# GpSimd writes the ones, batch 0's keys of the second attention are made early, and a stacking transfer covers two chunks

**Profile.** How to read it: one execution, slowest core, us unless ns; L and a number is a source line. 1 busy time by engine, 2 the same in 40 slices (tenths; PEclk the granted TensorE clock), 3 DMA queues, 4 the chain that set the end, 5 groups by cost and what they waited for, 6 DMA issues and landing times.

```text
span 1239.8 us, 33856 instructions
## 1 busy us (share of the span) xinstructions
PE 1103.2 (89%) x13958; PEld 780.1 (63%) x13958; DVE 861.2 (69%) x1768; ACT 824.6 (67%) x1198; POOL 626.1 (50%) x566
## 2 busy tenths in 40 slices
PE   4599999999999995879998599999999999995644
PEld 2167777777777663348996277777777777774523
DVE  4677777777777757883115677777777777847567
ACT  2278888887888773634443288788887887774645
POOL 3757667776667502421112666677766677401400
PEclk9699999999999997878999699999999999996566
DMA  5854545445454330010113855454444445300000
GB/s 152 171 131 116 138 126 132 129 117 138 121 134 127 99 106 1 1 43 18 52 27 83 166 123 138 121 141 122 123 129 131 128 123 134 84 3 1 1 1 18
DMA packets 143467, 119.29 MB, mean 96 GB/s; under 512 B 47625, under 2 KB 128657, under 8 KB 143249
## 3 DMA queue, kind: packets, MB, share of 16 engines
q1 hardware_dynamic: 143312, 117.12, 37.1%
HBM read 34.70 MB, written 0.52 MB: 28 GB/s over the span
## 4 chain that ended last, share of the span: by engine, by line
PE 77%; DVE 10%; SPq 4%; ACT 2%; DMA 2%; issue 2%; POOL 1%; POOLq 0%; ACTq 0%; DVEq 0%
PE ps L440 18%; PE ps L414 16%; PE ps L428 15%; PE ps L394 7%; PE ps L388 5%; PE ps L1160 5%; PE ps L1148 3%; SPq L291 2%; DMA arena<-k_parts 2%; PE ps L455 1%; PE ps L862 1%; SPq L305 1%; ACT probs L588 1%; PE ps L377 1%; DVE arena L1482 1%
## 5 line engine op out<-in xcount | busy, mean ns | idle before, releaser
L669 DVE TENSOR_REDUCE row_max<-ps 128x1 f32<-128x401 f32 (+1 forms) x1024 | 577.1, 573 | 162.4 <-PE ps L414 140.6
L588 ACT ACTIVATE probs<-ps 128x1024 f32<-128x1024 f32 (+1 forms) x416 | 425.7, 1023 | 92.8 <-PE ps L428 82.8
L414 PE MATMUL ps<-arena,q_max 96*128 96x401 bf16 (+1 forms) x1024 | 349.2, 345 | 21.9 <-DMA arena<-k_parts 16.2
L440 PE MATMUL ps<-probs,v_sb 128*18 128x128 f32 x6656 | 263.2, 276 | 0.7 <-ACT probs L588 0.7
L428 PE MATMUL ps<-q_cur,arena 112*128 112x128 bf16 (+1 forms) x3328 | 256.4, 220 | 0.0
L428 PEld LDWEIGHTS ps<-q_cur,arena 112*128 112x128 bf16 (+1 forms) x3328 | 219.1, 99 | 37.0 <-issue 10.0
L764 POOL TENSOR_TENSOR k_rest<-k_rest,k_parts 128x512 f32<-128x512 f32 (+1 forms) x128 | 122.1, 954 | 169.9 <-ACT k_rest L572 168.9
L440 PEld LDWEIGHTS ps<-probs,v_sb 128*18 128x18 f32 x6656 | 146.6, 97 | 82.5 <-issue 71.5
L414 PEld LDWEIGHTS ps<-arena,q_max 96*128 96x128 bf16 x1024 | 101.9, 100 | 133.2 <-issue 106.8
L602 POOL TENSOR_TENSOR ctx_r<-ctxT,ctx_r 128x512 fp32r<-128x512 f32 x84 | 107.1, 1275 | 136.0 <-ACT ctx_r L596 136.0
L394 PE MATMUL ps<-w_v,ctxT 128*128 128x128 f32 (+1 forms) x832 | 130.1, 278 | 1.8 <-ACT v_sb L581 1.8
(11 more groups left out here) (239 smaller groups left out, 1090.0 us busy)
## 6 DMA issues: line engine op xcount, KB each, us to landing
arena<-k_parts SPq DMA_DIRECT2D x576, 128.0 KB, 2.7
ctxT<-in_ctx SPq DMA_DIRECT2D x96, 256.0 KB, 3.0
arena<-in_w SPq DMA_DIRECT2D x16, 256.0 KB, 2.8
arena<-k_parts SPq DMA_DIRECT2D x192, 16.2 KB, 1.9
q_compact<-q_parts SPq DMA_DIRECT2D x24, 128.0 KB, 2.4
arena<-in_ones SPq DMA_DIRECT2D x4, 400.2 KB, 9.9
ctxT<-in_ctx SPq DMA_DIRECT2D x32, 32.5 KB, 2.3
x_tok<-in_x SPq DMA_DIRECT2D x1, 512.0 KB, 4.0
```

The source lines that it names most:

```text
L414: nc.tensor.matmul(ps[:, max_bank(u, ahead), 0:n], q_max[b.par][:, p, :, :], k_stack[b.par][0:QROWS, p, c0:c0 + n], start=True, stop=True) ...
L440: last = nc.tensor.matmul(ps[32 * j:32 * j + VW, PVB, 128 * s:128 * s + 128], v_sb[b.par][0:KT[t], t, p, :], probs[0:KT[t], buf_of(b, t), ...
L588: nc.scalar.activation(probs[0:KT[t], buf_of(b, t), :].rearrange("k (a c) -> k a c", a=2), SC[buf_of(b, t)][0:KT[t], :, :], ACT.Exp).then_ ...
L669: nc.vector.tensor_reduce(row_max[:, j, p:p + 1], ps[:, max_bank(u, ahead), 0:MAX_PART[j][1]], axis=AX.X, op=ALU.max).then_inc(s_red, 1)
```

**Starting point.**

| What | Value |
|---|---|
| Time, median of 3 runs | 1238.59 us (1234.6 to 1243.39) |
| The profiled execution: time, span | 1241.69 us, 1239.8 us |
| TensorE (PE) matmul, busy | 1103.2 us, 89% of the span |
| VectorE (DVE), busy | 861.2 us, 69% |
| ScalarE (ACT), busy | 824.6 us, 67% |
| GpSimd (POOL), busy | 626.1 us, 50% |
| DMA moved | 119.29 MB, 96 GB/s over the span |
| Stacking DMAs (arena<-k_parts): 512 keys | 576 issues of 128.0 KB, 2.7 us to landing |
| Stacking DMAs: 65 keys | 192 issues of 16.2 KB, 1.9 us to landing |
| DMAs of the ones (arena<-in_ones) | 4 issues of 400.2 KB, 9.9 us to landing |
| Chain that ended last: PE, SyncE's issues (SPq), DMA | 77%, 4%, 2% of the span |

**Computes.**

```
x = x + cross_attention(keys = values = ctx[b] (1601 x 128), query = layernorm(x), 16 heads of 8)   # twice, own weights
    energy = (q @ k^T) / sqrt(8);  attn = softmax(energy);  out = (attn @ v) @ Wo + bo
x = x + linear_attention(layernorm(x))
x = x + sum over the 2 best of 8 experts of  w_e * (gelu(layernorm(x) @ W1[e] + b1[e]) @ W2[e] + b2[e])
```

**Patch.**

- The ones are written by GpSimd (memset) into each half of the arena: both halves first thing in the kernel; for the second attention one half during the first pair of experts, the other ahead of the attention's loop. The DMAs of the ones and their input are gone. In the experts' layer the tiles in the arena change places, so that the first half is free for batch 0's stack.
- Chunks 2 and 3 of the keys of batch 0 of the second attention are made during the second pair of experts, and both stacking groups of that batch are issued at the end of SyncE's loads for that pair.
- A stacking DMA covers two chunks: 1024 keys, or 577. Six issues for each group, two groups for each batch, with one semaphore a group.

```diff
@@ -161,9 +161,10 @@
             return arena[:, at:at + n]
 
 
-        d_first, d_proj, d_rest, d_ones = sem("d_first"), sem("d_proj"), sem("d_rest"), sem("d_ones")
+        d_first, d_proj, d_rest = sem("d_first"), sem("d_proj"), sem("d_rest")
+        s_ones = sem("s_ones")
         d_ctx = [[sem(f"d_ctx{n}_{j}") for j in range(NCH)] for n in range(2)]
-        d_kst = [[sem(f"d_kst{n}_{j}") for j in range(NCH)] for n in range(2)]
+        d_kst = [[sem(f"d_kst{n}_{g}") for g in range(NCH // 2)] for n in range(2)]
         d_out = sem("d_out")
         d_qc = [sem(f"d_qc{n}") for n in range(2)]
         d_exp = [sem(f"d_exp{n}") for n in range(2)]
@@ -281,42 +282,38 @@
             sp.dma_start(ctxT[b.par][:, c0:c0 + n],
                          rows.rearrange("(c k) -> c k", c=D)[:, c0:c0 + n]).then_inc(d_ctx[b.par][j], 16)
 
-        def sp_stack(sp, b, j, reader=None):
+        def sp_stack(sp, b, g, reader=None):
             if reader:
 
-                wait(sp, s_S, nth(13, reader, min(4 * j + 3, NKT - 1)))
-            wait(sp, s_k3, nth(4, b, j))
-            c0, n = CHUNK[j]
+                wait(sp, s_S, nth(13, reader, min(8 * g + 7, NKT - 1)))
+            wait(sp, s_k3, nth(4, b, 2 * g + 1))
+            c0, n = CHUNK[2 * g][0], CHUNK[2 * g][1] + CHUNK[2 * g + 1][1]
             for slot, part in enumerate(K_SLOT):
                 sp.dma_start(k_stack[b.par][slot:QROWS:SLOTS, :, c0:c0 + n],
-                             k_parts[:, part, c0:c0 + n]).then_inc(d_kst[b.par][j], 16)
+                             k_parts[:, part, c0:c0 + n]).then_inc(d_kst[b.par][g], 16)
 
         def sp_xattn(sp, L):
             b0 = Bt(L, 0, 0)
             sp.wait_ge(s_xnT, 2 * LN_OF[f"x{L}"] + 1)
-            chunk = 0
-            for g, ahead in ((0, 1), (1, NCH)):
-                for j in range(chunk, ahead):
-                    sp_stack(sp, b0, j)
-                chunk = ahead
+            for g in range(2):
+                if L == 0:
+                    sp_stack(sp, b0, g)
                 sp.wait_ge(s_qs, 2 * L + g + 1)
                 half = slice(NTOK // 2 * g, NTOK // 2 * g + NTOK // 2)
                 for slot, part in enumerate(Q_SLOT):
                     sp.dma_start(q_compact[slot:QROWS:SLOTS, :, half], q_parts[:, part, half]).then_inc(d_qc[g], 16)
             for j in range(NCH):
                 sp_ctx(sp, b0 + 2, j)
-            for n in range(2):
-                sp.dma_start(arena[QROWS:SROWS, n * HALF:n * HALF + HALF], a["ones"]).then_inc(d_ones, 16)
-            for j in range(NCH):
-                sp_stack(sp, b0 + 1, j)
+            for g in range(2):
+                sp_stack(sp, b0 + 1, g)
 
             def pair(b2, first, last):
                 for b in (b2, b2 + 1):
                     for j in range(NCH):
                         if (b + 3).exists():
                             sp_ctx(sp, b + 3, j)
-                        if (b + 2).exists():
-                            sp_stack(sp, b + 2, j, reader=b)
+                        if j % 2 and (b + 2).exists():
+                            sp_stack(sp, b + 2, j // 2, reader=b)
 
             batches(L, pair)
             if L == 0:
@@ -407,7 +404,7 @@
                 pe.wait_ge(s_qmax, nth(1, b))
                 wait(pe, s_mrow, nth(1, b - 1))
             if p == 0:
-                pe.wait_ge(d_kst[b.par][j], use(16 * SLOTS, b))
+                pe.wait_ge(d_kst[b.par][j // 2], use(16 * SLOTS, b))
             banks = 4 if ahead else 2
             if u >= banks:
                 pe.wait_ge(s_red, nth(UNITS, b, u - banks))
@@ -484,7 +481,7 @@
 
         def pe_xattn(pe, L):
             b0, after = Bt(L, 0, 0), AFTER[L]
-            pe_keys_ahead(pe, b0, range(1 + L, NCH))
+            pe_keys_ahead(pe, b0, range(NCH if L else 1, NCH))
             pe.wait_ge(s_qf, 2 * L + 2)
 
             nc.tensor.matmul(ps[:, MX, 0:D], b_v[L][:, 0:1].broadcast_to([128, 128]), w_o[L][:, :],
@@ -502,7 +499,7 @@
             pe_mrow(pe, b0)
             pe.wait_ge(s_kf, nth(4, b0 + 1, 3))
             pe.wait_ge(s_V, nth(4, b0, 3))
-            pe.wait_ge(d_ones, 32 * (L + 1))
+            pe.wait_ge(s_ones, 2 * L + 1)
             pe.wait_ge(s_wr, L + 1)
 
             def pair(b2, first, last):
@@ -514,6 +511,8 @@
 
 
 
+                    if first and b.off:
+                        pe.wait_ge(s_ones, 2 * L + 2)
                     for t in range(NKT):
                         maximum(t, 0)
                         if t == NKT - 1 and (b + 1).exists():
@@ -566,7 +565,7 @@
             c0, n = CHUNK[j]
             ac.wait_ge(s_K, nth(4, b, j))
             pb = b - 1
-            wait(ac, d_kst[pb.par][j], use(16 * SLOTS, pb))
+            wait(ac, d_kst[pb.par][j // 2], use(16 * SLOTS, pb))
             nc.scalar.activation(k_parts[:, 0, c0:c0 + n], ps[:, bank, 0:n], ACT.Identity, bias=b_k[b.L][:, 0:1])
             wait(ac, s_k3, nth(4, b, j - 2))
             nc.scalar.activation(k_rest[:, j % 2, 0:n], ps[:, bank, 0:n], ACT.Identity,
@@ -627,7 +626,7 @@
 
         def act_xattn(ac, L):
             b0, after = Bt(L, 0, 0), AFTER[L]
-            act_keys_ahead(ac, b0, range(1 + L, NCH))
+            act_keys_ahead(ac, b0, range(NCH if L else 1, NCH))
             act_keys_ahead(ac, b0 + 1, range(1))
             for j in range(NCH):
                 act_V(ac, b0, j, PVB + j % 2)
@@ -769,6 +768,11 @@
             nc.gpsimd.tensor_tensor(k_parts[:, 2, c0:c0 + n], rest, k_parts[:, 1, c0:c0 + n],
                                     ALU.subtract).then_inc(s_k3, 1)
 
+        def pool_ones(po, L, n):
+
+            nc.gpsimd.memset(arena[QROWS:SROWS, n * HALF:n * HALF + HALF], ONES_BF).then_inc(s_ones, 1)
+            po.wait_ge(s_ones, 2 * L + n + 1)
+
         def pool_q(po, b, dst):
 
             off = b.number * S
@@ -800,6 +804,9 @@
             pool_qmax(po, b0 + 1)
             for j in range(2):
                 pool_low(po, b0 + 2, j)
+            if L:
+                po.wait_ge(s_cl, nth_split(b0 + 2, 1))
+                pool_ones(po, L, 1)
 
             def pair(b2, first, last):
                 for b in (b2, b2 + 1):
@@ -1068,17 +1075,17 @@
             v.sem_inc(g_arena, 1)
 
 
-        w_1 = [carve(512 * n, HID) for n in range(2)]
-        w_2 = [carve(1024 + 512 * n, HID).rearrange("h (c f) -> h c f", c=HC) for n in range(2)]
-        hT = [carve(2048 + 2048 * n, 2048).rearrange("h (c n) -> h c n", c=HC) for n in range(2)]
+        w_1 = [carve(HALF + 512 * n, HID) for n in range(2)]
+        w_2 = [carve(HALF + 1024 + 512 * n, HID).rearrange("h (c f) -> h c f", c=HC) for n in range(2)]
+        hT = [carve(HALF + 2048 + 2048 * n, 2048).rearrange("h (c n) -> h c n", c=HC) for n in range(2)]
 
         free_r = ctx_r[:, :, :, :].rearrange("c s j n -> c (s j n)")
         x_r = free_r[:, 0:2 * NTOK].rearrange("c (s n) -> c s n", s=2)
         w_1r = [free_r[:, 2 * NTOK:2 * NTOK + 2 * HID].rearrange("c (s h) -> c s h", s=2), w_1r_odd[:, :, :]]
-        selT = carve(6144, NTOK)[0:E_, :]
-        g_logit, g_exp, g_prob, g_top = (carve(7168 + 64 * n, 64).rearrange("q (t e) -> q t e", e=E_) for n in range(4))
-        g_one = [carve(7424 + 8 * n, TILES) for n in range(4)]
-        g_more, g_tie, g_sum = (carve(7680 + 512 * n, 512).rearrange("q (t e f) -> q t e f", e=E_, f=E_) for n in range(3))
+        selT = carve(0, NTOK)[0:E_, :]
+        g_logit, g_exp, g_prob, g_top = (carve(1024 + 64 * n, 64).rearrange("q (t e) -> q t e", e=E_) for n in range(4))
+        g_one = [carve(1280 + 8 * n, TILES) for n in range(4)]
+        g_more, g_tie, g_sum = (carve(1536 + 512 * n, 512).rearrange("q (t e f) -> q t e f", e=E_, f=E_) for n in range(3))
         UP = 4
 
         def experts(body):
@@ -1103,6 +1110,10 @@
                         wait(sp, m_dn, i * 4 + (2 * n - 2))
                     sp.dma_start(w_2[n], at(flat2, start, D * HID).rearrange("(h c f) -> h c f", h=128, c=HC)).then_inc(d_exp[n], 16)
                     sp.dma_start(b_1[n][:, :], at(flatb, start_b, HID).rearrange("(h c) -> h c", c=HC)).then_inc(d_exp[n], 16)
+                if i == 1:
+                    sp.wait_ge(g_b2, 1)
+                    for g in range(2):
+                        sp_stack(sp, Bt(1, 0, 0), g)
             experts(pair)
 
 
@@ -1178,6 +1189,9 @@
                         last.then_inc(g_b2, 1)
                     if k or i:
                         down(i, k - 1)
+                    if k == 1 and i == 1:
+                        pe.wait_ge(m_y, 2)
+                        pe_keys_ahead(pe, Bt(1, 0, 0), range(2, NCH))
 
             experts(pair)
             down(E_ // 2 - 1, 3)
@@ -1205,6 +1219,8 @@
                     if k == 1 and i == 0:
                         ac.wait_ge(g_selTp, 1)
                         nc.scalar.activation(selT.rearrange("e (a n) -> e a n", a=2), ps[0:E_, 0:2, :], ACT.Copy).then_inc(g_selT, 1)
+                    if k == 1 and i == 1:
+                        act_keys_ahead(ac, Bt(1, 0, 0), range(2, NCH))
```

(11 more changed lines are left out.)

**Forecast.** It took TensorE as the limit inside the two attentions, except at the start of each. Its terms, -8 - 2.5 + 1 + 3, made about -6.5 us, hence 1232 us, with a range of 1224 to 1243 us.

**Effect.** New time over old: 1.0154, so slower.

| | before | after |
|---|---|---|
| Time, median (lowest to highest) | 1237.86 us (1234.6 to 1243.39), 4 runs | 1257.85 us (1254.44 to 1258.18), 4 runs |
| Ratio, 95% interval | | 1.0154 (1.0125 to 1.0182) |
| The profiled execution: time, span | 1241.69, 1239.8 us | 1254.44, 1252.6 us |

The kernel became 1.5% slower. The profiled execution of after is its fastest one, and that of before is one of its slower ones, so the two traces show 12.8 us of the 20 us between the medians; where the rest lies no trace shows.

What follows compares the result with a forecast made beforehand.

Steps and rivals of the forecast that it cites:

- the way to the other side: At each batch's start: a stacked pair landing half a microsecond late in each of 28 batches would make 1246 us.
- The start of the second attention: Reductions start 2.5 us earlier, the 7 us key wait goes, a microsecond of hand-over: about 8 us less.
- The start of the first attention: Queries behind two chunks of keys make q_max some 5.5 us later; of the 9 us wait about 2.5 us stay gained.
- The ones written by GpSimd: Writing the ones on GpSimd takes 5.6 us for 6404 columns, in time that GpSimd has free.
- The experts: Two key projections add about 1 us to TensorE; expert 4's weights, behind the last stacking, make it wait some 3 us.

**Why the prediction was wrong.**

**The main cause.** A transfer of two chunks makes the next batch's first maximum wait for 1024 keys where it needs 512. Those keys may go out only after the eighth of thirteen score tiles, and at one boundary the last of their six transfers landed 10.7 us after the first issue, 1.6 us after TensorE had come to that maximum; at 15 of them it waited so, 0.6 to 1.7 us each. In the trace the two attentions' batches, from the copy of batch 0's outputs to that of batch 15's, grew from 759.3 to 777.6 us: 12.7 us of waits, and 5.3 us more busy time for the same matmuls, most of it at a lower granted clock. Pairing alone, put into the kernel before, gave 1257.04 us, as slow as the whole change (1257.85); with the pairing undone and the rest of the change kept it was 1229.92 us. With the same late transfers and nothing changed but the wait, the kernel took 1241.48 us when each chunk was awaited by itself, and 1284.37 us when both were. With only chunks 2 and 3 joined it took 1225.28 us, with only chunks 0 and 1 joined 1265.31 us. (The kernel before took 1236 us, the median beside each of these two groups of runs.)

**The step that failed.** The forecast's sum (6.5 us less, 1232 us) had no term for the loops over the batches: it took them as bound by TensorE, and unchanged. It named the late landing of the pair as the way to the other side, at half a microsecond a batch and 1246 us, which is outside its range of 1224 to 1243 us. The real price, from the two traces, is 18.4 us over 30 batch periods, 0.6 us on average, and 1.0 to 3.5 us in each of the first five. To see it, the rows of before would have had to be read as a deadline. The pair goes out when the eighth score tile is done, and in the trace of before the next batch's first maximum starts 9.5 us after that (105.24 to 114.74 us), 9.7 or 9.8 us in most batches. The same trace moves 128 KB for each issue of 0.65 us, and the last lands 2.7 us after its issue: twelve such transfers, as much as the six large ones move, make an estimate of 12 x 0.65 + 2.7 = 10.5 us. So there was no slack to spend: the pair would come 0.7 to 1.0 us late.

**The start of the second attention, forecast 8 us shorter.** Right in kind, a little low: from the layer norm's first output to the first scores it took 35.65 us instead of 45.81 us, 10.2 us less. The wait of 7.16 us for the first stacked chunk is gone, and the row of maxima was ready 4.5 us earlier (34.9 instead of 39.4 us behind the layer norm), where the forecast had 2.5.

**The start of the first attention, forecast 2.5 us shorter.** Wrong in sign by the two traces: the first scores come at 63.79 us, 0.65 us later than before. The forecast took 9 us for the wait that goes, and 5.5 us for the queries that stand behind two chunks of keys. That wait held only 7.5 us to gain, since the row of maxima was ready 7.8 us ahead of the first maximum (54.86 against 62.65 us) and the hand-over takes 0.25. And q_max, the queries as the maxima read them, came 6.3 us later (38.48 against 32.16 us), the reductions had a gap in them and ended 7.5 us later (57.5 against 50.0), and the row of maxima was ready 8.2 us later. With single chunks, the ones still written by GpSimd, batch 0's outputs were copied at 84.20 us instead of 90.83: the first attention's gain of 6.6 us was there, and the pairing took it.

**The ones written by GpSimd, forecast 5.6 us each and free.** Right: 5.43 us. With the pairing undone the batches were as short as before.

**The experts, forecast 1 us more for two key projections and 3 us more of waiting for weights.** Right: from their first to their last matmuls it took 114.8 us instead of 111.2. (The linear attention ahead of them, which the change doesn't touch, took 2.7 us less in the trace of after; no forecast had this, and its cause is not shown.) The timeline of after, SyncE's and TensorE's rows:

```profile
604.25 15.90 SPq L292 DMA_DIRECT2D arena<-k_parts  x12
620.19 0.60 SPq L1108 DMA_DIRECT2D arena<-in_w  x1
...
625.85 3.02 PE L1159 MATMUL ps<-ctx_r 128*128 128x512 f32 x12 [2.47 <-POOL ctx_r L1242]
```

The key projections take 1.03 us of TensorE. The load of expert 4's weights stands behind the twelve stacking issues, GpSimd splits the weights late, and TensorE waits 2.47 us. With 24 stacking issues there (the pairing undone) it waited 5.3 us; with 18 it was 2.4 us in the kernel that joins chunks 2 and 3, and 5.2 us in the one that joins chunks 0 and 1, so their number alone doesn't set the wait.

**What the merging was worth.** The Trainium skill ("DMA: Bandwidth & Descriptors", Rules for kernel authors) says to coalesce many small transfers, and, for overlap with compute, to issue a DMA early and to wait on its semaphore late. The traces bear out the second rule. Merging moved the issue later, which with chunks awaited singly cost nothing in the loops but delayed the start of the first attention. It moved the wait for the second chunk earlier, which with the same transfers cost 43 us. Of a gain by the first rule they show little: twelve transfers of 128 KB and six of 256 KB both took 10.6 us (median) from first issue to last landing where TensorE waited for them.

**What to carry to other kernels.**

A transfer that covers two pieces inherits the latest start of both and the earliest deadline of both. Before joining two, write down for each piece when its source is ready, when its destination is free, and when its first reader comes; join only pieces whose first reader comes late (here chunks 2 and 3: with only these joined, the rest of the change made the kernel 1.0% faster; with only chunks 0 and 1 joined it was 2.0% slower). And where a loop is bound by one engine with hardly any idle time, a change to what that engine waits for needs its own term in the sum, even if the change is meant for the prologue.

**What the runs showed of the hardware.**

- Waits of 1 to 3 us at the batch boundaries can cost more than their own length. In the first attention a batch with a wait of 1.6 us grew by 3.5 us, since TensorE's matmuls in that stretch ran at a mean granted clock of 0.93 instead of 1.00 (busy 27.51 instead of 25.40 us). In the second attention a batch with 1.2 us idle kept 1.00; but with only chunks 0 and 1 joined, one of that attention with a wait of 1.2 us ran at 0.94 (busy 27.61 us). What decides between the two these runs do not show.
- Fewer and larger packets did not lower the load on the DMA engines: with 88038 packets instead of 143467 for nearly the same bytes, the queue's share of the sixteen engines' span was 39.3% instead of 37.1%, and the median landing of a 256 KB stacking transfer took 5.2 us, of a 128 KB one 2.7 us. From the first issue to the last landing the two kinds took the same time, 10.6 us (medians where TensorE waited for them).
